# Adding the attention mask on VectorE instead of by one-row matrix products, in a gated cross-attention and feed-forward layer

## The edit

The products of a row of ones with the mask, which opened the four PSUM banks of each sequence, are taken out, and the first score product of each bank half starts the accumulation itself. The mask is added by VectorE: the one maximum reduction per bank becomes a memset of one column and four fused instructions, one per head, each of which adds the mask row to 128 columns of `T`, writes them back and leaves their maximum. The load of the mask waits for the maxima of the group before instead of its scores.

```diff
-        MB = sb("MB", [P, 2, GB, SEQ], F32R)
+        MB = sb("MB", [P, 2, GB, SEQ])
+        mask_gate = sb("mask_gate", [P, GB * NBANK])
...
             def load_mask_of(group):
                 g, par, half = group
-                sp.wait_ge(s_done, 2 * g - 2)
+                sp.wait_ge(top_done, 8 * g - 8)
                 load_mask(g, par)
...
                 dve.wait_ge(t_done, k + 1)
-                nc.vector.tensor_reduce(top[:, b, j, :], T[:, b, j, :, :], AX_X, ALU.max).then_inc(top_done, 1)
+                if b == 0 and j == 0:
+                    dve.wait_ge(mask_loaded[par], 16 * (half + 1))
+                nc.vector.memset(mask_gate[:, 4 * b + j:4 * b + j + 1], 0.0)
+                for i in range(4):
+                    last = nc.vector.tensor_tensor_reduce(
+                        out=T[:, b, j, i, :], in0=T[:, b, j, i, :], in1=MB[:, par, b, :], scale=1.0, scalar=-3.0e38,
+                        op0=ALU.add, op1=ALU.max, accum_out=top[:, b, j, i:i + 1])
+                last.then_inc(top_done, 1)
...
             def scores(group, b):
                 g, par, half = group
                 if b == 0:
-                    pe.wait_ge(mask_loaded[par], 16 * (half + 1))
                     pe.wait_ge(k_lo, 2 * g + 2)
...
-                for j in range(NBANK):
-                    nc.tensor.matmul(s_bank[j][:, :], ones_row[32 * j:32 * j + 1, :],
-                                     MB[32 * j:32 * j + 1, par, b:b + 1, :].broadcast_to([1, 4, SEQ]),
-                                     start=True, stop=False, skip_group_check=True)
                 for c in range(DC):
                     for a, w in PARTS:
                         for j in range(NBANK):
                             rows = slice(32 * j, 32 * j + 32)
                             last = nc.tensor.matmul(
                                 s_bank[j][:, c * 256:(c + 1) * 256], Q[a][rows, c, b * SEQ:(b + 1) * SEQ],
-                                K[w][rows, c, b, :, :].rearrange("p o k -> p (o k)"), start=False,
+                                K[w][rows, c, b, :, :].rearrange("p o k -> p (o k)"),
+                                start=((a, w) == PARTS[0]),
                                 stop=(c == DC - 1 and (a, w) == (0, 0)), skip_group_check=True)
```

More of the change, by code:

```diff
@@ L308, in load_mask @@
             def load_mask(g, par):
-                sp.dma_start(MB[:, par, :, :].rearrange("p b k -> p (b k)").bitcast(F32),
+                sp.dma_start(MB[:, par, :, :].rearrange("p b k -> p (b k)"),
                              mask_v[bass.ds(g, 1), :].broadcast_to([P, GT])).then_inc(mask_loaded[par], 16)
```

## The program it belongs to

```python
scores = jnp.einsum('bqhd,bkhd->bhqk', q, k)      # q from layernorm(x), k and v from ctx_1024
scores = scores + bias[None]
scores = jnp.where(mask, scores, -1000000000.0)   # mask: (64, 1, 1, 128), one row of keys per sequence
attn = jax.nn.softmax(scores, axis=-1)
out = jnp.einsum('bhqk,bkhd->bqhd', attn, v).reshape(B, T_q, H * D_K) @ Wo.T
x = x + jnp.tanh(g_xattn[0]) * out
x = x + jnp.tanh(g_ffn[0]) * ffn(layernorm(x))    # 2 rank-16 experts on a shared 256 -> 1024 -> 256 layer
```

## The kernel as it stood

| | before |
|---|---|
| time, median of 3 runs | 1024.1 us (1022.66 to 1025.54) |
| the profiled execution: time, span | 1025.34 us, 1023.6 us |
| granted TensorE clock, mean | 0.988 |
| PE busy | 967.6 us (95%), 10466 instructions |
| DVE (VectorE) busy | 721.7 us (71%), 1442 instructions |
| ACT (ScalarE) busy | 550.5 us (54%), 1002 instructions |
| POOL (GpSimd) busy | 571.8 us (56%), 591 instructions |
| chain that ended last | PE 85%, DVE 6%, ACT 5%, issue 2% |

### One profiled run, no edit

The page is one execution under the profiler, slowest core; times in us unless marked ns, Lnnn a source line. Parts: engine busy times, 40 slices in busy tenths (PEclk is TensorE's granted clock), DMA queues, the critical chain, the costliest instruction groups (busy, mean ns, idle before and its releaser), DMA issues.

```text
span 1023.6 us, 27917 instructions
## 1 busy us (share of the span) xinstructions
PE 967.6 (95%) x10466; PEld 894.3 (87%) x10466; DVE 721.7 (71%) x1442; ACT 550.5 (54%) x1002; POOL 571.8 (56%) x591
## 2 busy tenths in 40 slices
PE   3779999999999999999999999999999999999976
PEld 2369999999999999999999999999999999999876
DVE  2588777777777777777777777777777777776632
ACT  2155555565555556555555655555565555555533
POOL 4555555566555556655555665555566555556522
PEclk9799999999999999999999999999999999999999
DMA  7411110111111011111101111111111111100000
GB/s 197 153 37 38 43 59 28 57 58 49 56 41 56 27 54 56 48 54 42 56 31 51 56 52 50 43 54 33 49 56 56 46 48 51 37 28 22 19 14 11
DMA packets 54672, 51.65 MB, mean 50 GB/s; under 512 B 4962, under 2 KB 54242, under 8 KB 54626
## 3 DMA queue, kind: packets, MB, share of 16 engines
q1 hardware_dynamic: 53762, 51.01, 16.2%
q10 hardware_dynamic: 864, 0.00, 0.0%
HBM read 42.56 MB, written 8.44 MB: 50 GB/s over the span
## 4 chain that ended last, share of the span: by engine, by line
PE 85%; DVE 6%; ACT 5%; issue 2%; POOL 0%; ACTq 0%; DVEq 0%
PE i L1177 18%; PE y L1201 17%; PE s L1105 9%; PE o L1118 6%; PE y L1026 5%; PE i L1026 4%; PE i L1016 4%; PE y L1016 4%; PE i L1189 3%; PE y L1035 3%; PE y L1153 3%; PE s L1089 2%; DVE O_lo L754 2%; DVE Q_lo L754 2%; ACT O_hi L561 2%; ACT Q_hi L538 2%
## 5 line engine op out<-in xcount | busy, mean ns | idle before, releaser
L439 POOL TENSOR_TENSOR T<-T,top 128x512 f32<-128x512 f32 x256 | 265.7, 1053 | 319.0 <-DVE top L738 318.7
L446 POOL TENSOR_TENSOR H_lo<-hf,H_hi 128x512 fp32r<-128x512 f32 x128 | 162.8, 1295 | 107.2 <-ACT H_hi L601 107.2
L547 ACT ACTIVATE PT<-s 128x512 f32<-128x512 f32 x256 | 146.7, 599 | 128.3 <-PE o L1118 73.8
L729 DVE SCALAR_TENSOR_TENSOR T<-s,rstd,bias 128x512 f32<-128x512 f32 x256 | 184.9, 744 | 2.5 <-issue 1.7
L738 DVE TENSOR_REDUCE top<-T 128x4 f32<-128x512 f32 x256 | 166.5, 672 | 0.9
L1177 PE MATMUL i<-XT_lo,wi_hi 128*128 128x256 f32 x512 | 147.2, 288 | 1.2 <-DVE hf L809 1.2
L1201 PE MATMUL y<-wf_hi,H_lo 128*128 128x256 f32 x512 | 145.8, 285 | 2.5 <-POOL H_lo L446 2.5
L809 DVE SCALAR_TENSOR_TENSOR hf<-r,val,i 128x512 f32<-128x512 f32 x128 | 95.4, 746 | 74.6 <-ACT i L592 74.2
L1177 PE MATMUL i<-XT_hi,wi_lo 128*128 128x256 f32 x512 | 143.7, 281 | 0.0
L1177 PE MATMUL i<-XT_hi,wi_hi 128*128 128x256 f32 x512 | 143.6, 280 | 0.0
L1201 PE MATMUL y<-wf_lo,H_hi 128*128 128x256 f32 x512 | 143.1, 280 | 0.0
(11 more groups left out here) (142 smaller groups left out, 2219.0 us busy)
## 6 DMA issues: line engine op xcount, KB each, us to landing
CT<-ctx_t SPq DMA_DIRECT2D x32, 256.0 KB, 2.8
XL<-x_t SPq DMA_DIRECT2D x32, 256.0 KB, 2.7
XS<-x SPq DMA_DIRECT2D x32, 256.0 KB, 3.0
X<-x SPq DMA_DIRECT2D x32, 256.0 KB, 3.5
out<-X SPq DMA_DIRECT2D x32, 256.0 KB, 2.2
MB<-mask_scratch SPq DMA_DIRECT2D x32, 128.0 KB, 3.0
bias<-bias_scratch SPq DMA_DIRECT2D x4, 256.0 KB, 5.1
wi_raw<-wi_t SPq DMA_DIRECT2D x1, 1024.0 KB, 7.9
```

What stands on the lines that cost most here:

```text
L439: nc.gpsimd.tensor_tensor(T[:, b, j, :, :], T[:, b, j, :, :], top[:, b, j, :].unsqueeze(2).broadcast_to([P, 4, SEQ]), ALU.subtract).then_i ...
L446: nc.gpsimd.tensor_tensor(HS[1][:, 2 * n:2 * n + 2, :], hf[:, n % 2, :].rearrange("p (f t) -> p f t", f=2), HS[0][:, 2 * n:2 * n + 2, :].b ...
L547: act.activation(PT[:, j, :], s_bank[j][:, :], ACT.Exp).then_inc(exp_done, 1)
L729: nc.vector.scalar_tensor_tensor(out=T[:, b, j, :, :].rearrange("p i k -> p (i k)"), in0=s_bank[j][:, :], scalar=rstd1[:, par, b:b + 1], i ...
```

## A guess before measuring

TensorE, busy 95% of the span, was taken to set the time; a 1.0 us stall less 0.4 us saved gives 0.6 us a step, times 32, about 19 us more: 1043 us, range 1026 to 1064.

## Measured

The kernel now needs 8.9% more time.

| | before | after |
|---|---|---|
| time, median of 4 runs each | 1023.38 us | 1115.93 us (1108.24 to 1120.14) |
| ratio of after to before | | 1.0893, 95% interval 1.082 to 1.0967 |
| profiled execution: time, span | 1025.34 us, 1023.6 us | 1119.88 us, 1118.1 us |
| PE busy | 967.6 us (95%) | 987.7 us (88%) |
| DVE busy | 721.7 us (71%) | 945.2 us (85%) |

The change made the kernel 9% slower. The range of the prediction ended at 1064 us.

What follows compares the result with a forecast made beforehand.

Steps and rivals of the forecast that it cites:

- The first sequence's mask products are not on the path: TensorE, first sequence's block of four one-row products: they only fill the wait for O_lo, so removing them saves nothing.
- The second sequence's block saves 0.4 us a step: TensorE, second sequence's block of four one-row products: on the chain for 0.43 us, so removal saves about 0.4 us a step.
- A bank's four instructions and the memset make 1.1 us, 0.5 more than the reduction: VectorE, maxima of each bank: about 0.14 us fixed and 0.27 us for 128 columns per instruction, against 0.60 us now.
- The read-out of the maximum: VectorE, fused instruction: if it reads its maximum out slowly, the two banks ahead of XT_lo cost more; no size given.
- TensorE stalls 1.0 us at XT_lo: Two of eight banks precede XT_lo in VectorE's order and TensorE takes it up once done: about 1.0 us stall every step.
- The other six banks add 3 us to VectorE, and most of that goes into its 8 us of idle time: VectorE, the six banks not ahead of XT_lo: 3 us more work a step, mostly absorbed by some 8 us idle.
- The sum: Whole loop: 1.0 us stall less 0.4 us saved is 0.6 us a step, times 32, about 19 us more.

## Review

### Why the prediction was wrong

**The main cause.** Each fused instruction (it adds the mask to 128 columns and takes their maximum) reads two tensors from SBUF, T and the mask, and while GpSimd has an instruction under way (each of those in the loop reads SBUF too) such an instruction of VectorE stands still until that has ended. GpSimd subtracts for half of every step, so 215 of the 1024 fused instructions took up to 1.37 us in place of 0.28, 5.2 us a step. Part of it fell into VectorE's idle time, the rest reached TensorE. The numbers that show it: with GpSimd's subtractions cut to one column the longest fused instruction was 0.295 us, and the gap between changed and unchanged kernel shrank from 92.6 us to 17.6 us; with reductions of the same 128 columns, which read one tensor, in place of the fused instructions and GpSimd at full work, none was over 0.288 us and the kernel took 1041.9 us. A plain addition of the mask, an ordinary instruction, was held in the same way, up to 1.73 us.

**The split.** Over the 31 steps between the first and the last O_lo the changed kernel lost 83.2 us. Of these 17.3 us stay when GpSimd's work is cut (930.3 - 913.0 us), the cost of VectorE's longer work by itself; the other 65.9 us come by GpSimd. What else separates the two executions lies ahead of the first O_lo, where the clock varies from run to run. At the same mean granted clock of 0.992 the changed kernel took 1108.24 us and the unchanged one 1023.29 us, a difference of 85.0 us.

**"The first sequence's mask products are not on the path": right.** They ran while TensorE waited for O_lo. With all mask products gone, TensorE's wait for O_lo grew from 0.21 to 0.44 us a step.

**"The second sequence's block saves 0.4 us a step": wrong, it saves nothing.** With the mask products taken out and the one reduction left as it was, the kernel took 1032.2 us, ratio 1.0053 (1.0022 to 1.0085). The chain of waits had put 0.43 us of this block on the path, and that was true of the path that ended last; but a second path ran beside it, by ScalarE's first and second ReLU and VectorE's sum to the next hidden product, and ended within the same 0.1 us. From the start of ScalarE's r to that product it is 2.07 us with the block and 2.08 without. It could be read before the run: VectorE's sum ended at 509.90 and the product started at 509.95.

**"A bank's four instructions and the memset make 1.1 us, 0.5 more than the reduction": too much.** With GpSimd's subtractions cut, one follows the other after 0.21 us, and a bank takes 0.85 us, 0.25 more; the memset runs beside the first of them in most banks. The estimate took its fixed time from two instructions that read PSUM. The read-out of the maximum, feared as an extra price, takes 0.08 us beside the next instruction; plain reductions of the same width, without it, follow one another after 0.19 us. The Trainium skill, VectorE: DVE Perf Modes, Rules for kernel authors, advises to minimise the number of instructions; the trace agrees in direction: four plain reductions of 128 columns took 0.78 us, and one of all 512 took 0.60.

**"TensorE stalls 1.0 us at XT_lo": the right place, and a third of the size.** It waited there 0.7 us a step, but with GpSimd's subtractions cut only 0.34. So the step's own mechanism, longer work ahead of XT_lo, gives 0.34 us, and the rest comes by the holds, which the step did not have.

**"The other six banks add 3 us to VectorE, and most of that goes into its 8 us of idle time": the step that failed.** It had no term for standing still. All eight banks together brought 2.0 us of new work a step (8 x 0.25), and 5.2 us of holds on top. Held in this way, the maxima of the second sequence ran into the second residual: TensorE now waited 1.1 us a step for X, where before VectorE had waited 0.9 us for TensorE. Without the holds the step comes true: with GpSimd's subtractions cut, TensorE did not wait for X, and VectorE waited there 1.5 us a step for TensorE.

**The sum.** Without the holds the change costs 17.3 us over 31 steps, which looks like the 19 us that were predicted, but that is luck. The prediction had 1.0 us at XT_lo less 0.4 saved; the runs show 0.34 us at XT_lo, nothing saved, and 0.24 us more of waiting for O_lo. The holds, the other 65.9 us, were put at nothing.

**What was left out.** The prediction priced the new instruction by its width alone and never asked what it reads and who else is reading. The neighbours were in the trace of the kernel before: GpSimd's subtraction of 1.04 us stands right beside the maxima of the next bank (502.12 to 503.16 us, the maxima from 502.62). The Trainium skill, SBUF — State Buffer, SBUF: two separate sides, has the rule: VectorE and GpSimd share a pair of ports under an exclusive lock, which a VectorE operation with two SBUF inputs needs against a GpSimd operation that reads SBUF, and whichever starts first keeps it for its whole instruction. The runs here agree: held instructions end 0.14 to 0.16 us after GpSimd's when 128 columns wide and 0.55 us after when 512 wide, so their own work begins about when GpSimd's ends; and the hold works the other way too, as GpSimd took 1.74 us in place of 1.29 behind a held addition of 512 columns.

**What two tensor operands alone don't do.** In the changed kernel the addition of the bias also has two, but one of them in PSUM, and it is never held:

```profile
L730 DVE SCALAR_TENSOR_TENSOR T<-s,rstd,bias x256: 732/744/751, 31.4 to 1053.4; 128x512 f32<-128x512 f32 x128
```

It writes all 512 columns of T to SBUF, so the writing alone does not bring the hold either.

**What stays open.** Why the kernel without any mask products is 0.1 us a step slower than before, instead of equal, wasn't settled. Some 4 us of the changed kernel's later start aren't the clock's (see the last section), and which wait makes them wasn't looked into. The runs with GpSimd cut are single ones; their steps, not their totals, carry the split.

### What to carry to other kernels

Before an instruction on VectorE is priced, count its operands in SBUF: with two of them, add the waits for whatever GpSimd has under way at that place (here all of it reads SBUF), and read them from GpSimd's timeline; the same work with one operand in PSUM or in one-operand form stood free here. In a trace, a group whose longest is several times its median, and which ends at a fixed distance after another engine's instructions, is being held, and the idle time before it shows none of it. And the chain of waits names only the path that ended last: before a piece on it is counted as a gain, look how close the next path comes in.

### What the runs showed of the hardware

A held instruction counts as busy. VectorE rose to 85% busy and 945 us, of which 167.3 us are the fused instructions standing still; the idle time before them is 0.4 us in the whole trace.

A row of GpSimd instructions lets a waiting VectorE instruction in between, but only one: after the first of two subtractions the waiting fused instruction got through, and the next of the same bank stood for the whole second subtraction, 1.12 us in all. In 57 of the 256 banks two of the four fused instructions were held, in 101 one; the wide addition, one for a bank, was held in 96. Many short instructions of this kind can so be held more than once where a wide one is held once.

The granted clock in the stretch from 30 to 60 us, still in the start, differed between executions. TensorE had been busy for only 9.3 to 10.0 us of the first 30 in all of them, and the mean in the stretch was 0.88 of full speed in the profile of before, 0.62 in that of after and 0.61 in that of the kernel before with GpSimd cut (1 is 2.4 GHz, 0.5 is 1.2 GHz); the stretch from 90 to 1000 us had 1.00 in all three. The first O_lo came at 81.5, 92.7 and 88.9 us. The kernel without the mask products and with nothing put in had 0.63 and its first O_lo at 88.4 us; with four plain reductions in a bank it was 0.94 and 81.5 us. So about 7 us of a single run go with the clock and are no effect of the change. The changed kernel's start is some 4 us later still, as is that of the kernel with the plain addition (85.5 us at a clock of 0.96). For the third of the first three (us of the stretch, then busy us and instructions of each engine of PE, PEld, DVE, ACT and POOL, then the granted clock, DMA share and GB/s):

```profile
30.00:60.00 30.00, 28.39 (x112) 14.96 (x105) 13.99 (x22) 2.80 (x4) 3.35 (x11) 0.61 0.25 77
```
